# Expert outputs scattered to rows by node and choice instead of gathered, and a weight load moved behind the column loads

## The edit

Besides idx_x the kernel now works out idx_y, which gives each slot of an expert tile its row in routed_outputs: choice times 3200 plus node, or, for an empty slot, a row of its own behind those. GpSimd scatters every tile of outputs by idx_y, six tiles behind its gathers. The combine stage's loads become plain DMAs of SyncE, with the table stores between them, ten tiles behind. The fourth layer's weights are issued after the last column load.

```diff
+    YL = 6
-    routed_y = nc.dram_tensor("routed_outputs", (TE * P, D), F32, kind="Internal").ap()
+    routed_y = nc.dram_tensor("routed_outputs", ((2 * NT + TE) * P, D), F32, kind="Internal").ap()
+        idx_y = idx0[:, TE:2 * TE]
...
@@ SyncE
-            def store_outputs(i, b):
-                sp.wait_ge(ye_ok, i + 1)
-                sp.dma_start(routed_y[ds(i * P, P), :], ys[b]).then_inc(ys_out[b], 16)
-            with sp.Fori(0, ER) as j:
-                for b in range(2):
-                    store_outputs(j * 2 + b, b)
-            sp.wait_ge(l2_mm, TE)
-            for e in range(NX):
-                for j, a in enumerate((W11, W21, Wo)):
-                    sp.dma_start(W1_sb[j][:, e], a[e].rearrange("(k p) h -> p k h", p=P)).then_inc(w1_in, 16)
             def store_table1(i, b):
                 sp.wait_ge(t_ev[0], LEAD + i + (NT + 1))
                 sp.dma_start(table1[ds(i * P, P), :], tb1[b][:, 0:ROW]).then_inc(t_out[b], 16)
-            with sp.Fori(0, NT // 2) as i:
-                store_table1(i * 2, 0)
-                store_table1(i * 2 + 1, 1)
-            store_table1(NT - 1, 0)
+            for b in range(2):
+                sp.wait_ge(ys_out[b], 16 * ER)
+            for t in range(NT + 10):
+                if t < NT:
+                    for k in range(2):
+                        n = t * 2 + k
+                        if n >= RING:
+                            sp.wait_ge(comb_ok, n - RING + 1)
+                        at = (k * NT + t) * P
+                        sp.dma_start(ring[n % RING], routed_y[at:at + P, :]).then_inc(yg_in[n % RING], 16)
+                if t >= 10:
+                    store_table1(t - 10, t % 2)
...
@@ SyncE, behind the loop of column loads
+            for e in range(NX):
+                for j, a in enumerate((W11, W21, Wo)):
+                    sp.dma_start(W1_sb[j][:, e], a[e].rearrange("(k p) h -> p k h", p=P)).then_inc(w1_in, 16)
...
@@ GpSimd
-            pool.wait_ge(inv_ok, 1)
-            for i in range(TE):
-                if i >= XR:
-                    pool.wait_ge(xt_tr, i - XR + 1)
-                pool.indirect_dma_start(xt[i % XR], None, rows_x, ...idx_x...).then_inc(xt_in[i % XR], 16)
-            for b in range(2):
-                pool.wait_ge(ys_out[b], 16 * ER)
-            for n in range(2 * NT):
-                if n >= RING:
-                    pool.wait_ge(comb_ok, n - RING + 1)
-                pool.indirect_dma_start(ring[n % RING], None, routed_y, ...place_x...).then_inc(yg_in[n % RING], 16)
+            pool.wait_ge(inv_ok, 2)
+            for i in range(TE + YL):
+                if i < TE:
+                    if i >= XR:
+                        pool.wait_ge(xt_tr, i - XR + 1)
+                    pool.indirect_dma_start(xt[i % XR], None, rows_x, ...idx_x...).then_inc(xt_in[i % XR], 16)
+                if i >= YL:
+                    n = i - YL
+                    pool.wait_ge(ye_ok, n + 1)
+                    pool.indirect_dma_start(routed_y, bass.IndirectOffsetOnAxis(ap=idx_y[:, n:n + 1], axis=0),
+                                            ys[n % 2], None).then_inc(ys_out[n % 2], 16)
...
@@ DVE, the inversion: the one-hots carry node + 1, or node + 1 + NT * P for the second choice
+            step.done(dve.tensor_scalar(inv_own, iota_tile[:, 0:TE], float(P), node_id[:, 0:1], ALU.mult, ALU.add))
+            step.done(dve.tensor_scalar(inv_id[:, 1, :], inv_id[:, 0, :], float(NT * P + 1), None, ALU.add))
+            step.done(dve.tensor_scalar(inv_id[:, 0, :], inv_id[:, 0, :], 1.0, None, ALU.add))
...
-            dve.tensor_copy(idx_x[:, :], bank[7][:, 0:TE]).then_inc(inv_ok, 1)
+            step.done(dve.tensor_scalar(inv_v, bank[7][:, 0:TE], -1.0, None, ALU.add))
+            step.settle()
+            step.done(dve.tensor_scalar(inv_w, inv_v, float(NT * P), -float(NT * P), ALU.is_ge, ALU.mult))
+            step.done(dve.tensor_scalar(inv_empty, inv_v, 0.0, None, ALU.is_lt))
+            step.settle()
+            step.done(dve.tensor_tensor(inv_w, inv_w, inv_v, ALU.add))
+            step.done(dve.scalar_tensor_tensor(out=inv_empty, in0=inv_own, scalar=float(2 * NT * P + 1), in1=inv_empty,
+                                               op0=ALU.add, op1=ALU.mult))
+            step.settle()
+            dve.tensor_scalar(idx_x[:, :], inv_w, 0.0, None, ALU.max).then_inc(inv_ok, 1)
+            dve.tensor_tensor(idx_y[:, :], inv_empty, inv_v, ALU.add).then_inc(inv_ok, 1)
```

More of the change, by code:

```diff
@@ L281, in program @@
         inv_slot, inv_tile = [wk(10480 + a * 2 * NT, 2 * NT).rearrange("p (k t) -> p k t", k=2) for a in (2, 3)]
-        inv_id = wk(10480 + 8 * NT, NT)
+        inv_id = wk(10480 + 8 * NT, 2 * NT).rearrange("p (k t) -> p k t", k=2)
+        inv_v, inv_w, inv_empty, inv_own = [wk(10480 + 10 * NT + a * TE, TE) for a in range(4)]
         inv_toh = wk(5120, 2 * NT * TE).rearrange("p (c t) -> p c t", t=TE)
@@ L635, in _ @@
             pool.wait_ge(xn_out, 16 * NG)
-            pool.wait_ge(inv_ok, 1)
-            for i in range(TE):
-                if i >= XR:
-                    pool.wait_ge(xt_tr, i - XR + 1)
-                pool.indirect_dma_start(xt[i % XR], None, rows_x,
-                                        bass.IndirectOffsetOnAxis(ap=idx_x[:, i:i + 1], axis=0)
-                                        ).then_inc(xt_in[i % XR], 16)
-            for b in range(2):
-                pool.wait_ge(ys_out[b], 16 * ER)
-            for n in range(2 * NT):
-                if n >= RING:
-                    pool.wait_ge(comb_ok, n - RING + 1)
-                pool.indirect_dma_start(ring[n % RING], None, routed_y,
-                                        bass.IndirectOffsetOnAxis(ap=place_x[:, n % 2, n // 2:n // 2 + 1], axis=0)
-                                        ).then_inc(yg_in[n % RING], 16)
+            pool.wait_ge(inv_ok, 2)
[3 more added lines that the diff above has]
+                        pool.wait_ge(xt_tr, i - XR + 1)
+                    pool.indirect_dma_start(xt[i % XR], None, rows_x,
+                                            bass.IndirectOffsetOnAxis(ap=idx_x[:, i:i + 1], axis=0)
+                                            ).then_inc(xt_in[i % XR], 16)
+                if i >= YL:
[3 more added lines that the diff above has]
+                                            ys[n % 2], None).then_inc(ys_out[n % 2], 16)
             def column_onehots(i, b):
@@ L1857, in _ @@
             step.done(dve.tensor_scalar(inv_i[1], place_x[:, :, :], 7, None, ALU.logical_shift_right))
-            step.done(dve.tensor_scalar(inv_id, iota_b[:, :], float(P), node_id[:, 0:1], ALU.mult, ALU.add))
+            step.done(dve.tensor_scalar(inv_id[:, 0, :], iota_b[:, :], float(P), node_id[:, 0:1], ALU.mult, ALU.add))
+            step.done(dve.tensor_scalar(inv_own, iota_tile[:, 0:TE], float(P), node_id[:, 0:1], ALU.mult, ALU.add))
             step.settle()
@@ L1870, in _ @@
                 dve.tensor_scalar(inv_soh[c % 4], iota_p[:, :], inv_slot[:, c // NT, c % NT:c % NT + 1],
-                                  inv_id[:, c % NT:c % NT + 1], ALU.is_equal, ALU.mult).then_inc(inv_oh, 1)
+                                  inv_id[:, c // NT, c % NT:c % NT + 1], ALU.is_equal, ALU.mult).then_inc(inv_oh, 1)
             dve.wait_ge(inv_mm, 2 * NT)
-            dve.tensor_copy(idx_x[:, :], bank[7][:, 0:TE]).then_inc(inv_ok, 1)
+            step.done(dve.tensor_scalar(inv_v, bank[7][:, 0:TE], -1.0, None, ALU.add))
[9 more added lines that the diff above has]
+            dve.tensor_tensor(idx_y[:, :], inv_empty, inv_v, ALU.add).then_inc(inv_ok, 1)
             bucket_of_tiles(TE, NX, work[0:1, 9280:9280 + TE * (NX - 1)], work[0:1, 9700:9700 + TE],
```

## The computation

```python
logits = jnp.einsum('bsd,de->bse', xn, Wr) + br
top_vals, top_idx = jax.lax.top_k(logits, K)              # K = 2
w = jax.nn.softmax(top_vals, axis=-1)
...
    h = gelu(einsum(xn, W1[e]) + b1[e])                   # per expert e
    y_e = einsum(h, W2[e]) + b2[e]
    y = y + y_e * w_full[..., e, None]
```

## Baseline

| what | value |
|---|---|
| median of three runs | 2900.46 us |
| the profiled execution, its own time | 2896.57 us |
| its span | 2894.5 us |
| PE busy | 2283.8 us (79%) |
| DVE busy | 1804.2 us (62%) |
| POOL (GpSimd) busy | 1384.7 us (48%) |
| outputs of the first and of the last expert tile, start (DVE, line 1949) | 1099.5 and 1357.8 us |
| POOL busy in the expert stage, 1080 to 1358 us | 66.11 us of 278.00 |
| DVE busy in 1368 to 1432 us | 36.24 us of 64.00 |
| DMA share in 1358 to 1368, 1368 to 1432 us | 0.84, 0.68 |

### Its profile

The page is one execution under the profiler, slowest core; times in us unless marked ns, Lnnn a source line. Parts: engine busy times, 40 slices in busy tenths (PEclk is TensorE's granted clock), DMA queues, the critical chain, the costliest instruction groups (busy, mean ns, idle before and its releaser), DMA issues.

```text
span 2894.5 us, 48787 instructions
## 1 busy us (share of the span) xinstructions
PE 2283.8 (79%) x12917; PEld 1567.3 (54%) x12918; DVE 1804.2 (62%) x4162; ACT 1373.6 (47%) x2816; POOL 1384.7 (48%) x1525
## 2 busy tenths in 40 slices
PE   0299977776776378897578885888888699999998
PEld 0144434333443265565456664666666477777776
DVE  3978987888888775444469996666666631212211
ACT  0186656666666211221466663555555343333333
POOL 1377747777777102222588885777777400000000
PEclk9999989999999659998755556888888799999999
DMA  2071014533333311123521112333333300000000
GB/s 66 29 286 49 1 52 148 173 100 98 98 98 101 49 63 48 55 62 109 158 54 46 47 40 59 107 106 107 107 106 106 68 0 10 0 9 9 0 9 8
DMA packets 109825, 205.77 MB, mean 71 GB/s; under 512 B 29354, under 2 KB 73920, under 8 KB 106304
## 3 DMA queue, kind: packets, MB, share of 16 engines
q0 software_dynamic: 51776, 124.35, 16.0%
q1 hardware_dynamic: 57984, 80.69, 8.3%
HBM read 160.58 MB, written 44.37 MB: 71 GB/s over the span
## 4 chain that ended last, share of the span: by engine, by line
PE 35%; POOL 22%; DVE 20%; issue 14%; DVEq 4%; DMA 2%; ACT 1%; SPq 1%; ACTq 0%; POOLq 0%
POOL arena L607 12%; PE banks L946 12%; PE banks L974 6%; DVE work L1613 5%; POOL arena L656 5%; DVE X L1734 4%; PE banks L899 4%; PE banks L884 3%; PE banks L781 3%; DVE work L1721 2%; PE banks L797 2%; POOL arena L666 2%; DVE work L1612 1%; POOL work L607 1%; POOL work L649 1%
## 5 line engine op out<-in xcount | busy, mean ns | idle before, releaser
L607 POOL DMA_INDIRECT work<-relation_table,idx x416 | 397.4, 955 | 175.8 <-issue 121.5
L797 PE MATMUL banks<-work 128*128 128x416 f16 x1704 | 354.9, 353 | 147.2 <-DVE work L1613 143.1
L607 POOL DMA_INDIRECT arena<-gat_table,idx x416 | 394.3, 948 | 148.9 <-issue 125.7
L1231 ACT ACTIVATE work<-iota_tile,early 128x416 f16<-128x416 f16 x386 | 243.8, 632 | 233.3 <-PE banks L797 231.1
L1317 ACT ACTIVATE arena<-banks,bn_t,bn_s 128x320 f32<-128x320 f32 x320 | 196.3, 616 | 312.3 <-PE banks L946 312.1
L797 PEld LDWEIGHTS banks<-work 128*128 128x128 f16 x1704 | 133.9, 99 | 361.1 <-DVE work L1613 206.4
L1095 PE MATMUL banks<-arena 128*128 128x260 f32 x832 | 297.3, 499 | 25.8 <-DVE work L2159 18.7
L1613 DVE SCALAR_TENSOR_TENSOR work<-banks,early 128x256 f16<-128x256 f32 (+1 forms) x576 | 314.8, 600 | 0.7 <-PE banks L797 0.6
L2035 DVE SCALAR_TENSOR_TENSOR X<-banks,wf,X 128x256 f32 (+1 forms) x200 | 88.9, 480 | 350.0 <-PE banks L974 350.0
L619 POOL DMA_INDIRECT sorted_edges<-early x208 | 209.5, 1007 | 165.6 <-DVE early L1583 101.1
L2080 DVE TENSOR_REDUCE work<-banks 128x1024 f32 (+1 forms) x208 | 247.3, 1215 | 12.9 <-PE banks L1055 11.4
(11 more groups left out here) (326 smaller groups left out, 3938.7 us busy)
## 6 DMA issues: line engine op xcount, KB each, us to landing
relation_table<-work SPq DMA_DIRECT2D x25, 1024.0 KB, 4.0
work<-column_rows SPq DMA_DIRECT2D x104, 128.0 KB, 2.9
arena<-in_L_ffn_W_dram SPq DMA_DIRECT2D x16, 512.0 KB
routed_outputs<-work SPq DMA_DIRECT2D x58, 128.0 KB, 1.7
work<-relation_table,idx POOLq DMA_INDIRECT x416, 2.8
arena<-gat_table,idx POOLq DMA_INDIRECT x416, 2.8
arena<-in_L_ffn_W_dram SPq DMA_DIRECT2D x16, 256.0 KB, 7.0
sorted_edges<-early POOLq DMA_INDIRECT x208
```

The source lines that it names most:

```text
L607: pool.indirect_dma_start(dest[c][u], None, table, bass.IndirectOffsetOnAxis(ap=idx[:, at:at + 1], axis=0)).then_inc(arrived[c], 16)
L797: mm = pe.matmul(bank[at + f][:, 0:T], slot_oh[u][:, f * P:(f + 1) * P], tile_oh[u], start=(first and u == 0), stop=(last and u == 3))
L1231: step.done(act.activation(away[u - 1], iota_tile[:, :], ACT.Abs, scale=-1.0, bias=tiles[:, ds(j * 4 + u, 1)]))
```

## On the chip

Run time went down by 0.64%.

The changed kernel took 2882.28 us (median of four runs, 2879.32 to 2883.77) against 2901.11 us before: a ratio of 0.9936, with a 95% interval of 0.9919 to 0.9953, or 18.8 us less. The profiled execution took 2881.05 us, its span is 2879.3 us.

A forecast was written before the change was run, and what follows sets the result against it. Between last expert tile and first column load, GpSimd and its DMAs were taken to hold the kernel, afterwards DVE's own work. Terms 26 + 2 - 3 - 2 = 23 us less gave 2878 us, range 2866 to 2891 us.

The forecast's parts named there:

- 26 of the 28.4 us of DVE's waits go: Last expert tile to first column load: plain loads three tiles ahead remove 26 of DVE's 28.4 us waiting for gathered rows.
- The start gains 2 us: Start of the sums: last scatter (about 1 us issue, 3 landing) and plain load (2) replace store, gather, landing; about 2 us gained.
- 3 us are given back because table stores stand behind loads: SyncE's order: table stores behind loads waiting for DVE; last tables bunch up with only two buffers, about 3 us lost.
- The index arithmetic costs 2 us: Ahead of the expert stage: longer index arithmetic lies on the path and costs 2 us.
- The 58 scatters cost nothing: Expert stage: scatters of about 1 us each fit while GpSimd's gathers wait 183.4 us for PE; no cost.
- Moving the weights costs nothing where they land: Weights loaded about 380 us later meet the first attention gathers, whose rows DVE is not yet asking for; no cost.

## Review

### Why the prediction was right in direction and size, and where its terms were not

**The main cause.** The kernel is 18.8 us faster mainly because the sums of the combine stage no longer wait for GpSimd's gathers. From the first to the last sum the stage took 60.2 us before and 42.9 us after, 17.3 us less. Before, GpSimd needed 0.946 us for the median gather and mostly 0.30 us between two, so the last 49 of them started over 61.9 us. That it was this pace, and not the weights' traffic, shows in the kernel before with only the weights moved: the sums still took 63.0 us, and the kernel gained 3.5 us. With the scatter and the plain loads alone, the weights left where they were, the stage fell to 42.3 us, but it began 12.1 us later than in the changed kernel, and the kernel gained 8.1 us.

**"26 of the 28.4 us of DVE's waits go": mis-sized, 17.3 us.** This is the term of the sum that was most in error. The forecast was that DVE would be held by its own work alone. Of the 28.4 us, 6.1 us were the wait ahead of the first sum, which lies outside the stretch from the first sum to the last; I counted the start again in a term of its own. That left 22.3 us. DVE's work was the same (35.53 us busy before, 35.51 us after), but its idle time in the stage did not fall to 2 or 3 us: of 43.5 us, 8.0 us are still idle. 2.9 us are waits for ScalarE's square root (1.5 before). ScalarE is now often still busy with the tables of the group before: it waited for DVE's statistics ahead of the square root in one of the five groups, and in all five before. The rest, 5.1 us (1.7 us before: 61.0 - 35.5 - 22.3 - 1.5), are small gaps, among them 0.09 us between two sums in a row (one starts at 1388.69 us and takes 0.50, the next starts at 1389.28), where the program lets each sum wait for the one before; that earlier they lay under the waits for rows is the likely reading, not a tested one.

**"The start gains 2 us": right by luck, 1.7 us.** Both sides of this difference were put too low. I put the last scatter at about 4 us from issue to landed and the plain load at 2, 6 us in all; the scatter took 7.72 us, and the stretch from the last expert output to the first sum 10.6 us. DVE's 5.78 us one-hot of column tiles runs at that moment, and GpSimd's instruction ended 0.83 us after it. With the one-hot moved behind the sums the scatter took under 1 us and the sums started 5.8 us earlier. For the kernel before I added up 1.72 + 3.87 + 3.35 = 8.9 us, and the stretch took 12.3 us: the 3.35 us are the landing of the last gather, while the rows of the first landed 5.3 us after GpSimd was done with it. With only the weights moved away these rows landed after 1.8 us, so it was the weights' traffic that held them. The 3.87 us of the first gather were the same hold by the one-hot, and they stood in the forecast already. The Trainium skill bears on this in "SBUF — State Buffer", section "Who interferes with whom": a DVE instruction with two SBUF inputs contends with a GpSimd instruction that reads SBUF, and whoever issues first gets the ports for the whole instruction. The one-hot has two SBUF inputs and the scatter takes its row numbers from SBUF, and the trace agrees in that the scatter was held to the end. The section also infers that such an instruction leaves descriptor generation alone, as that needs to write. An indirect DMA was held by it all the same, 6.26 us against 0.99 us; whether it was the reading of the row numbers alone that was held, no run here shows.

**"3 us are given back because table stores stand behind loads": the pattern came, its cost hardly.** Table stores did go out behind loads that waited for DVE, and ScalarE waited 5.2 us for table stores to land instead of 2.8 us. Inside the sums this can have cost at most the 1.4 us by which DVE's waits for the square root grew. The tables did not bunch up at the end: from the last sum to the last table store it took 11.7 us, and 13.5 us before. These 1.8 us less were in no term, and they come with TensorE's granted clock. In the first 7 us of this stretch it was 0.61 before, mostly the lower level of 1.2 GHz, after TensorE had stood idle for 3.5 us; after the change it was 1.00, the level of 2.4 GHz, and TensorE had not been idle for more than 0.6 us. The table matmuls of 128x264 in these 7 us took 0.65 us each before and 0.39 us each (median) after. The other traces agree: with a granted clock of 0.59 to 0.65 there the stretch took 12.5 and 13.5 us, with 1.00 it took 11.7 to 12.0 us.

The danger of this order was on the other side: a store that waits for its table holds up the loads behind it. With stores 7 tiles behind the loads instead of 10 the kernel took 2900.18 us, which is the time before the change; with 9 it took 2882.53 us. The distance in the change is one at which this costs nothing.

**"The index arithmetic costs 2 us": right.** The first expert output starts 2.4 us later (1099.5 to 1101.9 us).

**"The 58 scatters cost nothing": right, but for the last one.** From the first to the last expert output it took 258.3 us before and after, with GpSimd busy 58.6 us more in that stage.

**"Moving the weights costs nothing where they land": nearly so, and it is needed.** They were issued from 1706.3 to about 1722 us, 347 us later than before, ahead of the first attention gather at 1726.4 us. In the two profiled executions the attention layer took 1.7 us longer after the change (534.1 against 532.4 us), but this does not follow the weights: it took 532.4 us in the kernel before with only the weights moved, 532.6 to 533.3 us in the other three kernels that load them there, and 533.3 and 533.5 us in the two changed kernels that load them in their old place. Nor does it follow the clock granted at its start, which was 0.81 after the change, and 0.81 also with only the weights moved. What the 1.7 us come from stays open. In their old place they would have cost 10.7 us of the 18.8. Most of that is traffic and not SyncE's order: with ScalarE issuing them, and SyncE's order as in the changed kernel, the gain was 10.0 us and the first sum came 7.1 us late, because the last scatter landed 3.7 us later and the first load took 5.5 us instead of 2.1.

The sum was 23 us and the measured gain is 18.8 us. The terms as the traces have them are 17.3 + 1.7 + 1.8 - 2.4 = 18.4 us. That the sum came this close is in part luck: the waits gave 8.7 us less than forecast, and the end of the stage gave 1.8 us where 3 us were to be lost, 4.8 us the other way.

### What to carry to other kernels

Where a permutation is needed between two stages, put the indirect DMAs in the stage in which GpSimd has time; here the stage fed by indirect DMAs went at GpSimd's pace of some 1.25 us for each tile of 128 rows, even with the DMA engines half idle (a share of 0.51). An engine's waits are not all there to be gained: take the one ahead of the stage off, and count the gaps that lay under them. On a queue that works in order, a store between loads must be placed so late that its data is ready when the queue comes to it, and bulk loads with time to spare belong where nobody waits for a small transfer.

### What the runs showed of the hardware that was not expected

- GpSimd's indirect DMA ended 0.83 us after DVE's 5.78 us tensor_tensor on two SBUF inputs, in both kernels: 6.26 us for a scatter, 3.87 us for a gather, against 0.99 and 0.95 us for the median ones. Plain DMAs were not held: in the kernel before SyncE issued the weights beside the same instruction, one per 0.5 us or so. The Trainium skill says this of plain DMAs in "DMA: Bandwidth & Descriptors", section "SWDGE vs HWDGE vs iDMA": those issued by SyncE or ScalarE don't take the path that DVE can block. The trace agrees.
- The last scatter, of 128 KB, landed 3.7 us later with 6 MB of weights under way from ScalarE's queue, and a plain load of 128 KB took 5.5 us instead of 2.1. Issuing them from separate engines did not keep small transfers clear of large ones.
